# A two-layer attention and feed-forward kernel: ternary weights made and turned by DMA inside the first attention

## The chip, the cores and the metric
One Trainium2 chip, one core, written in Bass with the instruction order of every engine set by hand. The metric is device microseconds of one launch: before the change 2448.38 (median of three runs, 2447.18 to 2448.93).

## The reference
`x` is 4 x 256 x 512, the context 4 x 1601 x 512, all fp32. Four residual blocks, each on a row-normalised `x`:

```python
x = x + xattn0(layernorm(x), ctx)   # softmax((x Wq' + bq)(ctx Wk' + bk)' / sqrt(512)) @ ctx
x = x + ffn0(layernorm(x))          # bitlinear(relu(bitlinear(x, w_up))**2, w_down)
x = x + xattn1(layernorm(x), ctx)   # 32 query heads, 4 key/value heads of 128, over ctx and x
x = x + ffn1(layernorm(x))          # base projection plus two of 28 rank-8 experts
# bitlinear(x, w): x rounded to int8 by row; w to {-1, 0, 1} * s, s = mean(|clip(w, -1, 1)|) + 1e-5
#   ternary: round(clip(w / s)), that is (w > s/2) - (w < -s/2); w_up is 2048x512, w_down 512x2048
```

## The kernel before
Products that need fp32 accuracy are three fp16 ones: every operand is split into a high and a low half (ScalarE scales and rounds to fp16, VectorE subtracts), and `mm3` (L55) multiplies hi-hi, hi-lo and lo-hi. Each stage is one block; a block's end joins all engines.

**prepare (L201).** Loads and splits `Wq0`, `Wk0`, makes `M = Wq'Wk` on TensorE (`m_split`), splits `Wk1`, `Wv1`, the first batch's context (`natural_hi`, `natural_lo`: `ctx_raw` to `ctx_nat`) and takes the row moments of `x`. The context (13 row tiles, in cuts of 4, 4, 4 and 1) is turned by DMA transposes into `ctx_T` (`turn_context`, L166), all issued by SP.

**attention0 (L338).** A loop over four batches. TensorE's order in a batch: the *second* layer's context keys for head 0 and 1 (`keys`, eight cuts), between them the turned tokens and the four query cuts, and the column `cc`; scores of query tile 0; keys of head 2; scores of tile 1 with the transposes of tile 0's probabilities between; keys of head 3; attended product of tile 0 with the transposes of tile 1; attended product of tile 1; thirteen value tiles. Scores have one PSUM bank for each cut, transposes share two banks, everything else shares two more: a product waits until VectorE has split what lay two products earlier in its bank (`p_free`). ScalarE's `keys_hi`, `probs_hi`, `exps`, VectorE's `keys_lo` (`k_stage`), `probs_lo` (`probT`), `bias` (four row maxima at L616, then the softmax bias), `row_sum` and `attended` (`x_all`, L669) follow that order. SP stores finished keys and values to DRAM scratch.

Woven into the batch are two unrelated jobs. Sixteen pieces a batch of `Wq1` and `Wo1` (128x512) are loaded and stored by ScalarE's queue and split by ScalarE (L508) and VectorE (`weights_lo`, L610) to DRAM scratch for the second attention. And `magnitudes` (L646) clamps and sums 128x512 slices of `w_up` and `w_down`, four pairs a batch, for the ternary scale. VectorE's part from head 3's first keys on, in its own order:

```python
for g in range(NG):
    weights_lo(b, 8 + g)
    probs_lo(b, 1, (g,))
magnitudes(b, 1)
weights_lo(b, 12)
weights_lo(b, 13)
attended(b, 0)
row_sum(b, 1, chain)
weights_lo(b, 14)
weights_lo(b, 15)
attended(b, 1)
```

**ffn0 (L879).** A first block loads both weights again (2 x 4 MB), forms the scale from the summed parts by a product with ones, makes ternary values on VectorE (L944, L945), turns them on TensorE (L962, L973) and copies them to `up_T` and `down_T` on ScalarE (L985, L991). A second block runs the token loop: quantised tokens (L1121 on), up product, relu, quantised hidden row, turn, down product.

**attention1 (L1179) and ffn1 (L1664)** are not touched.

Of the kernel before, what the change touches and what calls it, by code (L numbers as in the profile page):

```python
# [5 lines left out]
fp32 = mybir.dt.float32  # L6
# [19 lines left out]
NFP = F // 128  # L26
# [78 lines left out]
def build(nc, x, ctx4, Wq0, bq0, Wk0, bk0, Wup, Wdn, Wq1, Wk1, Wv1, Wo1, baseW, gateW, loraA, loraB, out):  # L105
# [5 lines left out]
    with ExitStack() as keep:  # L111
# [14 lines left out]
        with ExitStack() as a:  # L126
# [5 lines left out]
                "ctx": a.enter_context(nc.sbuf_tensor("ctx_raw", [128, KT0, D], fp32)),  # L132
# [4 lines left out]
                "xln": a.enter_context(nc.sbuf_tensor("xln0", [128, QT, D], fp32)),  # L137
# [4 lines left out]
            }  # L142
            prepare(nc, ps, K, M, x, ctx4, Wq0, bq0, Wk0, bk0, Wk1, Wv1)
            attention0(nc, ps, K, M, ctx4, Wq1, Wo1, Wup, Wdn, k_scr, v_scr, wq_scr, wo_scr)
        ffn0(nc, ps, K, Wup, Wdn)
# [8 lines left out]
def load_context(sp, M, ctx4, b):  # L154
    for j, tiles in enumerate(CUT_TILES):
        if j < len(CUT_TILES) - 1:
            sp.dma_start(M["ctx"][:, tiles[0]:tiles[-1] + 1, :],
                         ctx4[b:b + 1, tiles[0] * 128:(tiles[-1] + 1) * 128, :].rearrange("a (t p) d -> p (a t) d", p=128)
                         ).then_inc(M["loaded"][j], 16)
        else:  # L160
            sp.dma_start(M["ctx"][0:REST, KT0 - 1, :],
                         ctx4[b:b + 1, (KT0 - 1) * 128:NC, :].rearrange("a p d -> p (a d)")
                         ).then_inc(M["loaded"][j], 16)
# [26 lines left out]
def natural_hi(nc, M, kt):  # L190
    r = context_rows(kt)
    nc.scalar.activation(M["nat"][0:r, 0, kt, :], M["ctx"][0:r, kt, :], ACT.Copy, scale=SX).then_inc(M["nat_hi"], 1)


def natural_lo(nc, M, kt):
    r = context_rows(kt)
    nc.vector.scalar_tensor_tensor(M["nat"][0:r, 1, kt, :], M["ctx"][0:r, kt, :], SX, M["nat"][0:r, 0, kt, :],
                                   ALU.mult, ALU.subtract).then_inc(M["nat_lo"], 1)


def prepare(nc, ps, K, M, x, ctx4, Wq0, bq0, Wk0, bk0, Wk1, Wv1):  # L201

    with ExitStack() as c:
# [6 lines left out]
        raw = sb("w_raw", [128, 4, DC, 512], fp32)  # L210
# [3 lines left out]
        s_w = [sem(f"p_w{i}") for i in range(4)]  # L214
# [4 lines left out]
        weights = (Wq0, Wk0, Wk1, Wv1)  # L219

        @block.sync
        def _(sp):
            for i in range(2):
                sp.dma_start(raw[:, i], weights[i].rearrange("(c p) n -> p c n", p=128)).then_inc(s_w[i], 16)
            load_context(sp, M, ctx4, 0)
            for j in range(2):
                turn_context(sp, M, 0, j)

        @block.gpsimd
        def _(pool):  # L230
# [5 lines left out]
            pool.wait_ge(s_id, 4)  # L236
# [8 lines left out]
        def _(act):  # L245
# [3 lines left out]
            def weight_hi(i):  # L249
                dst = (spl[:, 0, 0], spl[:, 1, 0], K["wk"][:, 0], K["wv"][:, 0])[i]  # L250
# [3 lines left out]
            def context_hi(cut):  # L254
                act.wait_ge(M["loaded"][cut], 16)
                for kt in CUT_TILES[cut]:
                    natural_hi(nc, M, kt)
# [4 lines left out]
            for i in (2, 3):  # L262
                act.dma_start(raw[:, i], weights[i].rearrange("(c p) n -> p c n", p=128)).then_inc(s_w[i], 16)
            act.wait_ge(s_id, 1)
            context_hi(0)
# [3 lines left out]
            context_hi(1)  # L269
            weight_hi(2)  # L270
            context_hi(2)
            context_hi(3)
            weight_hi(3)

        @block.vector
        def _(dve):

            def weight_lo(i):
                hi, lo = ((spl[:, 0, 0], spl[:, 0, 1]), (spl[:, 1, 0], spl[:, 1, 1]),
                          (K["wk"][:, 0], K["wk"][:, 1]), (K["wv"][:, 0], K["wv"][:, 1]))[i]  # L280
# [5 lines left out]
            def context_lo(cut):  # L286
                for kt in CUT_TILES[cut]:
# [5 lines left out]
            context_lo(0)  # L293
# [4 lines left out]
            context_lo(1)  # L298
# [3 lines left out]
            context_lo(2)  # L302
            context_lo(3)
# [11 lines left out]
            weight_lo(3)  # L315
# [22 lines left out]
def attention0(nc, ps, K, M, ctx4, Wq1, Wo1, Wup, Wdn, k_scr, v_scr, wq_scr, wo_scr):  # L338


    with ExitStack() as c:
# [7 lines left out]
        prob = sb("prob0", [128, NC], fp32)  # L349
        pT = sb("probT0", [128, 2, KT0, 128], fp16)  # L350
        kst = sb("k_stage", [128, 2, 2, NCP], fp16)
        vst = sb("v_stage", [128, KVH, KT0, 2, HD], fp16)
        xT = sb("xT0", [128, 2, DC, NTOK], fp16)
        q32 = sb("q32", [128, DC, NTOK], fp32)
# [3 lines left out]
        fraw = sb("fp_raw", [128, 2, 512], fp32)  # L358
# [21 lines left out]
        assert NFP == NB * KVH  # L380
# [4 lines left out]
        f_loaded, f_clamped, f_summed = sem("f_loaded"), sem("f_clamped"), sem("f_summed")  # L385
# [7 lines left out]
        k_stored, v_stored = [sem(f"k_stored{i}") for i in range(2)], sem("v_stored")  # L393
        w_hi, w_lo, padded = sem("w_hi"), sem("w_lo"), sem("padded")
# [27 lines left out]
        def piece(b, i):  # L422


            if i < 8:
                return Wq1[i // 2 * 128:(i // 2 + 1) * 128, bass.ds(b * 1024 + i % 2 * 512, 512)], wq_scr[bass.ds(b, 1), i]
            return Wo1[bass.ds(b * 1024 + (i - 8) * 128, 128), :], wo_scr[bass.ds(b, 1), i - 8]

        @block.sync
        def _(sp):  # L430
            def ffn_pieces(n):

                if n:
                    sp.wait_ge(f_summed, 2 * n)
                sp.dma_start(fraw[:, 0, :], Wup[n * 128:(n + 1) * 128, :]).then_inc(f_loaded, 16)
                sp.dma_start(fraw[:, 1, :], Wdn.rearrange("h (q n) -> (h q) n", n=512)[n * 128:(n + 1) * 128, :]
                             ).then_inc(f_loaded, 16)

            def batch(b):
                if b == 0:  # L440
                    for n in (2, 3):
                        turn_context(sp, M, 0, n)
                if b < NB - 1:
                    sp.wait_ge(M["nat_lo"], (b + 1) * KT0)
                    load_context(sp, M, ctx4, b + 1)
# [15 lines left out]
            def value_stores(b, k, t0, t1):  # L461
                sp.wait_ge(v_staged, b * len(VPARTS) + k + 1)
                for h in range(KVH):
                    sp.dma_start(v_scr[b, h, :, t0 * 2 * HD:t1 * 2 * HD],
                                 vst[:, h, t0:t1].rearrange("p t s n -> p (t s n)")).then_inc(v_stored, 16)
# [5 lines left out]
            sp.wait_ge(v_stored, 64 * KVH * (NB + 1))  # L471
            for s in w_stored:
                sp.wait_ge(s, 16 * (NP // 2 * NB + 1))

        @block.gpsimd
        def _(pool):

            nc.gpsimd.memset(kst[:, :, :, NC - 1:NCP], 0.0).then_inc(padded, 1)
            nc.gpsimd.memset(vst[:, :, KT0 - 1], 0.0).then_inc(padded, 1)

        @block.scalar
        def _(act):
# [3 lines left out]
            act.sem_inc(v_stored, 64 * KVH)  # L486
            for s in w_stored:
                act.sem_inc(s, 16)

            act.wait_ge(padded, 2)  # L490

            def load_piece(b, i):
                act.dma_start(wraw[:, i % 2, :], piece(b, i)[0]).then_inc(w_loaded[i % 2], 16)

            def store_piece(b, i):

                act.wait_ge(w_lo, b * NP + i + 1)
                act.dma_start(piece(b, i)[1].rearrange("a p n -> p (a n)"),
                              wspl[:, i % 2].rearrange("p s n -> p (s n)")).then_inc(w_stored[i % 2], 16)

            def weights_hi(b, i):
                if i:
                    store_piece(b, i - 1)
                if i + 1 < NP:
                    load_piece(b, i + 1)
                act.wait_ge(w_loaded[i % 2], 16 * (b * (NP // 2) + i // 2 + 1))
                act.wait_ge(w_stored[i % 2], 16 * (b * (NP // 2) + i // 2 + 1))
                nc.scalar.activation(wspl[:, i % 2, 0, :], wraw[:, i % 2, :], ACT.Copy, scale=SW).then_inc(w_hi, 1)  # L508
# [1384 lines left out]
```

## Time and profile before
| | us |
|---|---|
| median of the runs | 2448.38 |
| profiled execution, its own time | 2446.61 |
| its span (first to last instruction) | 2444.8 |
| prepare | 0 to 49.79 |
| first attention | 49.79 to 542.7 |
| ternary weights | 542.7 to 580.6 |
| feed-forward loop | 580.6 to 680.3 |
| second attention, last feed-forward | 680.3 to 2444.8 |

A stretch row gives its borders and length, then busy time and instruction count of TensorE (PE), its weight loads (PEld), VectorE (DVE), ScalarE (ACT) and GpSimd (POOL), the granted TensorE clock (1.00 is full speed), the DMA engines' busy share and GB/s. A timeline row gives start, duration, engine, line, operation, output and input tile, count, and in brackets the idle time before it with what ended it. `ACTq` and `SPq` are the queues from which a DMA is issued; the duration there is that of issuing.

### The profile page before, as it was taken

The numbers are of one execution on the slowest core, as the hardware profiler recorded it, in microseconds if no ns is written. First come the engines' busy times: TensorE is split into PE (matmuls) and PEld (weight loads), VectorE is DVE, ScalarE is ACT, GpSimd is POOL, SyncE is SP. The second block draws the span as 40 slices with busy tenths as digits, with TensorE's granted clock in tenths as the row PEclk, the third lists the DMA queues.
The fourth block names the chain that finished last, engine by engine and source line by source line (L and its number), as shares of the span: only waits on it lengthen the run. The fifth ranks groups of instructions, "written<-read, shape, count | busy, mean of one in ns | idle before, by whom it ended". The sixth has DMA issues, their size and how long they took to land. (4 is left out here: it accounts for less than half of the span.)

```text
span 2444.8 us, 41379 instructions
## 1 busy us (share of the span) xinstructions
PE 2258.7 (92%) x15248; PEld 1462.6 (60%) x15248; DVE 1777.0 (73%) x2743; ACT 1367.7 (56%) x2091; POOL 10.5 (0%) x20
## 2 busy tenths in 40 slices
PE   6999999975859999999899999999999989999978
PEld 3444444433337676776667676676666657667655
DVE  4454545448758887888788888788878878888866
ACT  3333333314446666666566666566666666666641
POOL 0000000000000000000000000000000000000000
PEclk8999999996979999999999999999999999999999
DMA  7566666542058999999999999999999998999981
GB/s 227 184 163 220 172 226 172 175 162 106 0 152 167 182 162 174 165 190 201 176 189 150 184 166 199 201 159 189 170 161 181 193 200 166 176 179 164 161 140 37
DMA packets 1133315, 411.96 MB, mean 169 GB/s; under 512 B 1074258, under 2 KB 1076306, under 8 KB 1132626
## 3 DMA queue, kind: packets, MB, share of 16 engines
q1 hardware_dynamic: 1111554, 371.77, 76.3%
q10 hardware_dynamic: 21584, 37.76, 4.6%
q8 instruction: 119, 1.95, 0.3%
q14 instruction: 58, 0.48, 0.1%
HBM read 98.52 MB, written 45.63 MB: 59 GB/s over the span
## 5 line engine op out<-in xcount | busy, mean ns | idle before, releaser
L1329 ACT ACTIVATE weights<-ps,row_max 128x1024 f32<-128x1024 f32 (+1 forms) x512 | 525.0, 1030 | 425.7 <-DVE row_max L1400 425.6
L1398 DVE TENSOR_REDUCE row_max<-ps 128x1 f32<-128x1024 f32 (+1 forms) x512 | 552.2, 1119 | 220.6 <-PE ps L59 208.2
L1379 DVE SCALAR_TENSOR_TENSOR weights<-weights,row_sum 128x1857 f16<-128x1857 f32 x256 | 549.9, 2148 | 27.1 <-ACT weights L1335 27.1
L1335 ACT ACTIVATE weights<-weights,row_sum 128x1857 f16<-128x1857 f32 x256 | 472.9, 1847 | 125.9 <-DMA weightsT<-weights 79.4
L57 PE MATMUL ps<-weightsT,values 128*128 128x256 f16 (+1 forms) x1920 | 523.6, 273 | 1.5 <-issue 1.5
L58 PE MATMUL ps<-weightsT,values 128*128 128x256 f16 (+1 forms) x1920 | 523.2, 272 | 0.3 <-issue 0.3
L59 PE MATMUL ps<-weightsT,values 128*128 128x256 f16 (+1 forms) x1920 | 523.3, 273 | 0.0
L57 PE MATMUL ps<-keys,qT 128*128 128x512 f16 (+1 forms) x1024 | 373.3, 365 | 35.7 <-ACT weights L1329 27.4
L58 PE MATMUL ps<-keys,qT 128*128 128x512 f16 (+1 forms) x1024 | 372.3, 364 | 0.0
L59 PE MATMUL ps<-keys,qT 128*128 128x512 f16 (+1 forms) x1024 | 371.8, 363 | 0.0
L57 PEld LDWEIGHTS ps<-weightsT,values 128*128 128x128 f16 (+1 forms) x1920 | 187.6, 98 | 28.2 <-issue 2.8
L58 PEld LDWEIGHTS ps<-weightsT,values 128*128 128x128 f16 (+1 forms) x1920 | 188.0, 98 | 26.1 <-issue 0.5
L59 PEld LDWEIGHTS ps<-weightsT,values 128*128 128x128 f16 (+1 forms) x1920 | 187.6, 98 | 22.0
L57 PEld LDWEIGHTS ps<-keys,qT 128*128 128x128 f16 x1024 | 100.3, 98 | 152.0 <-ACT weights L1329 25.7
L58 PEld LDWEIGHTS ps<-keys,qT 128*128 128x128 f16 x1024 | 101.3, 99 | 109.0 <-issue 4.9
L59 PEld LDWEIGHTS ps<-keys,qT 128*128 128x128 f16 x1024 | 100.4, 98 | 104.6 <-issue 4.6
L57 PE MATMUL ps<-xT,wq_s 128*128 (+1 forms) x512 | 140.2, 274 | 0.9 <-DVE values L1379 0.9
L58 PE MATMUL ps<-xT,wq_s 128*128 (+1 forms) x512 | 140.2, 274 | 0.0
L59 PE MATMUL ps<-xT,wq_s 128*128 (+1 forms) x512 | 140.0, 273 | 0.0
L610 DVE SCALAR_TENSOR_TENSOR wp_spl<-wp_raw,wp_spl 128x512 f16<-128x512 f32 x64 | 44.2, 690 | 93.0 <-ACT wp_spl L508 92.7
L57 PE MATMUL ps<-ctx_T,wk_split 128*128 128x512 f16 (+1 forms) x256 | 82.6, 342 | 26.2 <-DVE k_stage L610 14.5
L508 ACT ACTIVATE wp_spl<-wp_raw 128x512 f16<-128x512 f32 x64 | 40.3, 629 | 113.6 <-DMA wp_raw<-in_L_xattn_Wq_dram 43.6
(271 smaller groups left out, 3173.9 us busy)
## 6 DMA issues: line engine op xcount, KB each, us to landing
values<-v_scr SPq DMA_DIRECT2D x16, 832.0 KB, 5.9
k_scr<-k_stage SPq DMA_DIRECT2D x16, 801.0 KB, 6.2
keys<-k_scr SPq DMA_DIRECT2D x16, 801.0 KB, 6.3
ctx_raw<-in_ctx_dram SPq DMA_DIRECT2D x12, 1024.0 KB, 10.4
v_scr<-v_stage SPq DMA_DIRECT2D x48, 256.0 KB, 2.9
wp_raw<-in_L_xattn_Wq_dram ACTq DMA_DIRECT2D x32, 256.0 KB, 5.0
wq_scr<-wp_spl ACTq DMA_DIRECT2D x32, 256.0 KB, 4.2
wp_raw<-in_L_xattn_Wo_dram ACTq DMA_DIRECT2D x32, 256.0 KB, 2.8
```

The source lines that it names most:

```text
L57: nc.tensor.matmul(out, a[0], b[0], start=start, stop=False)
L58: nc.tensor.matmul(out, a[0], b[1], start=False, stop=False)
L59: return nc.tensor.matmul(out, a[1], b[0], start=False, stop=stop)
L508: nc.scalar.activation(wspl[:, i % 2, 0, :], wraw[:, i % 2, :], ACT.Copy, scale=SW).then_inc(w_hi, 1)
L610: nc.vector.scalar_tensor_tensor(dst, src, scale, hi, ALU.mult, ALU.subtract).then_inc(done, 1)
L1329: nc.scalar.activation(sc[:, q, o:o + w], scores_half(f), ACT.Exp, bias=mx[:, q, 2:3], scale=1.0 / (SQ * SX), accum_out=rs[:, q, f:f + 1]) ...
L1335: nc.scalar.activation(hl[:, q, 0, 0:NK], sc[:, q, :], ACT.Copy, scale=rs[:, q, 3:4]).then_inc(h_done, 1)
L1379: nc.vector.scalar_tensor_tensor(dst, src, scale, hi, ALU.mult, ALU.subtract).then_inc(done, 1)
L1398: last = nc.vector.reduce_max(mx[:, q, f:f + 1], scores_half(f), AX.X)
```

## The change
- **Weight pieces to GpSimd.** All 64 pieces of `Wq1` and `Wo1` are loaded, scaled (twice: to fp16 and, in place, in fp32), subtracted and stored by GpSimd alone, in a queue of its own. ScalarE and VectorE lose them.
- **Ternary weights inside the attention.** Pieces are now 128x1024. In batches 0 and 1 `magnitudes` sums `w_up` and `w_down`, eight pieces a batch. At the start of batch 2 the scale is formed (the product with ones joins the `cc` bank) and in batches 2 and 3 `ternary` makes eight pieces each of `w_up` and `w_down`; SP turns them by DMA transposes into `up_T` and `down_T`, between its key stores. The first block of `ffn0` is gone; its statistics lead the token loop's block.
- **Rings.** `ctx_raw` shrinks from 13 to 8 tile slots: cuts 2 and 3 are loaded after `natural_lo` of cuts 0 and 1. `v_stage` shrinks to two parts of four tiles: ScalarE waits at tiles 0, 4, 8 and 12 for the stores of the part that it overwrites. `down_T` takes the memory of `ctx_raw`; `xln` and `q32` lie in `prob`.
- **Maxima per 512.** Each score cut signals for itself, and VectorE takes its maximum (`maximum`) as soon as it is done; only the last is left in `bias`.
- **prepare.** Context splits of tiles 4 to 11 stand between the four `m_split` passes; `Wv1`'s split moves to the start of the first attention's block. Batches 2 and 3 are written out instead of looped.

```diff
 # VectorE, one batch
+            def batch(b, more, ffn, sums=False):
...
-                weights_lo(b, 0)
+                if not sums:
+                    ffn(b, 0)
                 for i in range(DC):
                     query_lo(b, i)
...
-                        weights_lo(b, 1)
+                if not sums:
+                    ffn(b, 1)
...
                 dve.wait_ge(p_ready, p_at(b, "c", 0))
+                if sums:
+                    thresholds(pbank(n))
...
                 keys_lo(b, 1, (3,))
-                weights_lo(b, 2)
-                weights_lo(b, 3)
+                if sums:
+                    ffn(b, 0)
+                    ffn(b, 1)
+                maximum(b, 0, 0)
+                maximum(b, 0, 1)
+                maximum(b, 0, 2)
                 bias(b, 0, 2, chain)
                 keys_lo(b, 2, (1, 2, 3))
-                magnitudes(b, 0)
+                ffn(b, 2)
                 for g in range(NG):
-                    weights_lo(b, 4 + g)
+                    if g < NG - 1:
+                        maximum(b, 1, g)
                     probs_lo(b, 0, (g,))
+                    if g == 1:
+                        ffn(b, 3)
                 row_sum(b, 0, chain)
                 bias(b, 1, 3, chain)
                 keys_lo(b, 3, (1, 2, 3))
+                ffn(b, 4)
...
                 attended(b, 0)
+                ffn(b, 5)
                 row_sum(b, 1, chain)
-                weights_lo(b, 14)
-                weights_lo(b, 15)
+                ffn(b, 6)
                 attended(b, 1)
+                ffn(b, 7)
 # SP, one batch (ffn_weights: in batches 2 and 3 turn piece n once it is made, then load piece n + 2)
+                ffn_piece(b, 0)
+                ffn_piece(b, 1)
...
+                ffn_weights(b, 0)
+                ffn_weights(b, 1)
+                key_store(b, 0)
+                key_store(b, 1)
+                ffn_weights(b, 2)
+                key_store(b, 2)
+                ffn_weights(b, 3)
+                ffn_weights(b, 4)
+                key_store(b, 3)
+                ffn_weights(b, 5)
+                ffn_weights(b, 6)
+                ffn_weights(b, 7)
 # VectorE, the ternary values
+                nc.vector.tensor_scalar(fgt[:, :], fraw[:, n % 2, :], tot[:, i, 3:4], None, ALU.is_lt).then_inc(f_half, 1)
...
+                nc.vector.scalar_tensor_tensor(tern[:, n % 2, :], fraw[:, n % 2, :], tot[:, i, 2:3], fgt[:, :],
+                                               ALU.is_gt, ALU.subtract).then_inc(f_used, 1)
 # GpSimd, piece n of 64
+                nc.gpsimd.tensor_scalar(wspl[:, s, 0, :], wraw[:, s, :], SW, None, ALU.mult).then_inc(w_hi, 1)
+                pool.wait_ge(w_hi, n + 1)
+                nc.gpsimd.tensor_scalar(wraw[:, s, :], wraw[:, s, :], SW, None, ALU.mult).then_inc(w_scaled, 1)
+                pool.wait_ge(w_scaled, n + 1)
+                nc.gpsimd.tensor_tensor(wspl[:, s, 1, :], wraw[:, s, :], wspl[:, s, 0, :], ALU.subtract).then_inc(w_lo, 1)
+                if n + 2 < NB * NP:
+                    load_piece(n + 2)
+                pool.wait_ge(w_lo, n + 1)
+                pool.dma_start(piece(n)[1], wspl[:, s].rearrange("p s n -> p (s n)")).then_inc(w_stored[s], 16)
```

## Rows read from the trace of the kernel before

**Rows 1.** Stretches: borders, length, busy by engine, clock, DMA, as explained above.
```profile
49.79:542.70 492.91, 448.94 (x2512) 222.87 (x2512) 233.36 (x445) 173.04 (x355) 0.00 (x0) 0.98 0.60 183
542.70:580.60 37.90, 16.06 (x132) 13.92 (x132) 30.86 (x38) 16.52 (x32) 2.08 (x3) 0.50 0.58 222
680.30:2444.80 1764.50, 1691.82 (x12068) 1171.69 (x12068) 1415.16 (x2068) 1116.60 (x1610) 3.73 (x4) 0.98 0.92 171
```
**Rows 2.** TensorE's waits, first attention: total us, times, longest.
```profile
PE ps L57 <- DVE k_stage L610: 18.9, 13, 3.2
...
PE ps L57 <- DVE x_all L669: 7.9, 4, 2.5
PE ps L57 <- DVE probT L610: 7.8, 4, 2.0
```
**Rows 3.** Timeline of TensorE, batch 2 (which starts near 296 us).
```profile
320.45 0.20 PE L57 MATMUL ps<-ctx_T,wk_split 128*128 128x65 f16 x1 [0.42 <-DVE cc L699]
...
355.87 0.39 PE L57 MATMUL ps<-ctx_T,wk_split 128*128 128x512 f16 x1 [3.23 <-DVE k_stage L610]
```
**Rows 4.** Timeline of ScalarE and VectorE, batch 2.
```profile
344.31 0.37 ACTq L498 DMA_DIRECT2D wq_scr<-wp_spl  x1
...
348.38 0.63 ACT L508 ACTIVATE wp_spl<-wp_raw 128x512 f16<-128x512 f32 x1 [3.81 <-DMA wp_raw<-in_L_xattn_Wq_dram]
...
352.98 2.02 DVE L616 TENSOR_REDUCE mx<-ps 128x1 f32<-128x512 f32 x4
...
384.45 0.69 DVE L610 SCALAR_TENSOR_TENSOR wp_spl<-wp_raw,wp_spl 128x512 f16<-128x512 f32 x1 [1.16 <-ACT wp_spl L508]
```
**Rows 5.** Timeline of VectorE around the ternary block.
```profile
546.18 0.17 DVE L97 TENSOR_TENSOR yhf<-yhf 128x8 f32<-128x8 f32 x1
...
580.60 1.00 DVE L1121 TENSOR_SCALAR xlnf<-x_all,mvf,yhf 128x512 f32<-128x512 f32 x2 [3.08 <-PEq L896]
```
**Rows 6.** Stretch: the first ten microseconds of the token loop.
```profile
580.00:590.00 10.00, 4.40 (x18) 2.03 (x19) 5.29 (x16) 2.19 (x5) 0.00 (x0) 0.53 0.00 0
```
**Rows 7.** Groups of VectorE: busy us, mean ns, idle before.
```profile
L610 DVE SCALAR_TENSOR_TENSOR wp_spl<-wp_raw,wp_spl 128x512 f16<-128x512 f32 x64 | 44.2, 690 | 93.0 <-ACT wp_spl L508 92.7
...
L655 DVE TENSOR_REDUCE ffn_part<-fp_raw 128x512 f32 (+1 forms) x32 | 20.3, 675 | 0.0
...
L945 DVE SCALAR_TENSOR_TENSOR ffn_tern<-ffn_raw,tot,ffn_gt 128x2048 bf16<-128x2048 f32 x8 | 18.8, 2351 | 0.3
...
L652 DVE TENSOR_SCALAR fp_raw<-fp_raw 128x512 f32<-128x512 f32 x32 | 12.1, 419 | 0.8 <-DVE k_stage L610 0.7
...
L944 DVE TENSOR_SCALAR ffn_gt<-ffn_raw,tot 128x2048 bf16<-128x2048 f32 x8 | 10.2, 1281 | 1.6 <-DMA ffn_raw<-in_L_ffn_w_up_dram 1.5
```
**Rows 8.** Group of ScalarE: the weight pieces.
```profile
L508 ACT ACTIVATE wp_spl<-wp_raw 128x512 f16<-128x512 f32 x64 | 40.3, 629 | 113.6 <-DMA wp_raw<-in_L_xattn_Wq_dram 43.6 <-DMA wp_raw<-in_L_xattn_Wo_dram 37.4 <-issue 25.4
```
**Rows 9.** Timeline of SP's queue, end of batch 0 (value tiles 138 to 174 us).
```profile
161.28 6.64 SPq L171 DMA_TRANSPOSE ctx_T<-ctx_nat  x2
...
178.38 9.35 SPq L171 DMA_TRANSPOSE ctx_T<-ctx_nat  x4
187.77 4.69 SPq L464 DMA_DIRECT2D v_scr<-v_stage  x8
```
**Rows 10.** DMA issues: size of each, median us to landing.
```profile
k_scr<-k_stage SPq DMA_DIRECT2D x16, 801.0 KB, 6.2
...
fp_raw<-in_L_ffn_w_up_dram SPq DMA_DIRECT2D x16, 256.0 KB, 2.8
```
**Rows 11.** Timeline of GpSimd.
```profile
542.86 0.29 POOL L923 CAST id_b<-id 128x128 bf16<-128x128 f16 x1
543.83 1.64 POOL L926 TENSOR_TENSOR yhf<-vef,mhalf 128x8 f32<-128x8 f32 x1 [0.68 <-DVE vef L91]
```
**Rows 12.** Timelines of VectorE and TensorE, end of the preparation.
```profile
46.08 2.28 DVE L282 SCALAR_TENSOR_TENSOR wv_split<-w_raw,wv_split 128x2048 f16<-128x2048 f32 x1
...
49.79 0.60 PE L57 MATMUL ps<-ctx_T,wk_split 128*128 128x512 f16 x1 [9.66 <-PEq L756]
```

More of the change, by code:

```diff
@@ L25 @@
 FC = F // 128
-NFP = F // 128
+NFP = F * D // (128 * 1024)
+CTX_SLOTS = 8
 KVH = 4
@@ L213, in prepare @@
         wb32 = sb("wb32", [128, DC], fp32)
-        s_w = [sem(f"p_w{i}") for i in range(4)]
+        s_w = [sem(f"p_w{i}") for i in range(3)]
         s_var, s_pow, s_ch = sem("p_var"), sem("p_pow"), sem("p_ch")
@@ L224, in _ @@
                 sp.dma_start(raw[:, i], weights[i].rearrange("(c p) n -> p c n", p=128)).then_inc(s_w[i], 16)
-            load_context(sp, M, ctx4, 0)
+            for j in range(2):
+                load_context(sp, M, ctx4, 0, j)
+            load_context_rest(sp, M, ctx4, 0)
             for j in range(2):
@@ L284, in weight_lo, with context_lo @@
                                                ALU.mult, ALU.subtract).then_inc(s_lo, 1)
-            def context_lo(cut):
-                for kt in CUT_TILES[cut]:
+            def context_lo(*tiles):
+                for kt in tiles:
                     dve.wait_ge(M["nat_hi"], kt + 1)
@@ L485, in _ @@
                 act.sem_inc(s, 16)
[L486 to L508, printed above, removed]
+            for s in v_stored:
+                act.sem_inc(s, 32 * KVH)
+            act.wait_ge(padded, 1)
             def exps(b, q, some):
@@ L651, in magnitudes, with totals, thresholds @@
+            def totals():
+                dve.wait_ge(f_used, 2 * NFP)
                 for i in range(2):
-                    nc.vector.tensor_scalar(fraw[:, i, :], fraw[:, i, :], 1.0, -1.0, ALU.min, ALU.max).then_inc(f_clamped, 1)
+                    last = nc.vector.reduce_sum(tot[:, i, 0:1], K["part"][:, i, :], AX.X)
+                last.then_inc(f_total, 1)
+            def thresholds(bank):
                 for i in range(2):
-                    dve.wait_ge(f_clamped, 2 * n + i + 1)
@@ L655, in magnitudes @@
-                    nc.vector.tensor_reduce(K["part"][:, i, bass.ds(n, 1)], fraw[:, i, :], AX.X, ALU.add,
-                                            apply_absolute_value=True).then_inc(f_summed, 1)
+                    last = nc.vector.tensor_scalar(tot[:, i, 1:2], bank[:, 4 + i:5 + i], 1.0 / (F * D), EPS, ALU.mult, ALU.add)
+                last.then_inc(f_totalled, 1)
+                dve.wait_ge(f_totalled, 1)
+                for i in range(2):
+                    nc.vector.tensor_scalar(tot[:, i, 2:3], tot[:, i, 1:2], 0.5, None, ALU.mult)
+                    last = nc.vector.tensor_scalar(tot[:, i, 3:4], tot[:, i, 1:2], -0.5, None, ALU.mult)
@@ L746, in batch @@
                 assert chain.n == CH, chain.n
-            with dve.Fori(0, NB - 1) as b:
-                batch(b, True)
-            batch(NB - 1, False)
+            dve.wait_ge(wv_hi, 1)
+            lo(K["wv"][:, 1].rearrange("p c n -> p (c n)"), M["wv_raw"][:, :, :].rearrange("p c n -> p (c n)"), SW,
+               K["wv"][:, 0].rearrange("p c n -> p (c n)"), wv_lo)
+            with dve.Fori(0, 2) as b:
+                batch(b, True, magnitudes)
+            batch(2, True, ternary, sums=True)
+            batch(NB - 1, False, ternary)
         @block.tensor
@@ L822, in query, with batch @@
                 last.then_inc(p_ready, 1)
-            with pe.Fori(0, NB) as b:
+            def batch(b, sums=False):
                 keys(b, 0, (0,))
@@ L850, in _ @@
                                    [M["wb"][:, s, j:j + 1] for s in range(2)], j == 0, j == DC - 1)
+                if sums:
+                    pe.wait_ge(f_total, 1)
+                    last = nc.tensor.matmul(out[:, 4:6], M["ones"][:, 0:1].to_broadcast([128, 128]),
+                                            tot[:, :, 0:1].rearrange("p a c -> p (a c)"), start=True, stop=True)
                 last.then_inc(p_ready, 1)
@@ L876, in _, with ffn0 @@
                     last.then_inc(p_ready, 1)
-def ffn0(nc, ps, K, Wup, Wdn):
+            with pe.Fori(0, 2) as b:
+                batch(b)
+            batch(2, sums=True)
+            batch(NB - 1)
+def ffn0(nc, ps, K, M):
     with ExitStack() as c:
```

331 lines of the change are left out of this document (146 added, 185 removed).

## The prediction, made before the changed kernel was run
> **What bounds the kernel now.** I read the table of stretches first [rows 1]. The second attention, from 680.3 us, takes 1764.5 us with TensorE busy 1691.8, and the change leaves its instructions alone. The four parts ahead of it are where the change works: weight preparation to 49.79 us, the first attention to 542.7, the ternary-weight block to 580.6, the feed-forward loop to 680.3. The first attention is TensorE's: 448.9 of 492.9 us busy at a granted clock of 0.98. The ternary block is not: TensorE is busy 16 of 38 us at half clock, and VectorE 30.9.
>
> Then the waits of TensorE in the first attention [rows 2]: 18.9 us in 13 waits for VectorE's `k_stage`, 7.8 in four for `probT`, 7.9 in four for `x_all`. These 34.6 us are most of TensorE's idle 44.0; some 4 us more are the drain of the last tile, the rest the short waits between. I take 38 us, 9.5 a batch, as what the order of VectorE and ScalarE costs. Batch 2 shows the largest [rows 3]: 3.23 us within head 3's keys. The `probT` waits are the four starts of a second attended product, the `x_all` waits the four second value tiles, both about 2 us each. Last, what made VectorE late there [rows 4]. ScalarE stood 3.81 us for a `wp_raw` transfer with a finished transpose behind it; VectorE then had weight pieces and four maxima (2.02 us) ahead of head 3's first key split, and at 384.45 one more piece, the last of two, directly ahead of `x_all`.
>
> **The ternary block goes.** What stays of it is the statistics chain, over at 546.18 + 0.17 = 546.35 us; the feed-forward's own tokens start at 580.60 [rows 5]. Eight thresholds of 1.28 and eight ternary passes of 2.35 us lie between, and a join. The token work can now follow directly: -34.3 us. The half clock (0.50 through the block, rows 1) costs nothing extra: it was still 0.53 in 580 to 590 us, so the loop's first products ran slow already [rows 6].
>
> **The same work inside the first attention.** VectorE loses 64 piece splits of 0.69 us (44.2) and, per pair of 512-wide slices, a clamp of 0.42 and a sum of 0.68 each [rows 7]. A 1024-wide magnitude piece is about 0.7 + 1.2 = 1.9 us, a ternary piece, half of the 2048-wide rows, (1.28 + 2.35)/2 = 1.8. Eight a batch make about 15 us, against 11.0 + 8.8 = 19.8 before, so VectorE's sum falls by some 5 us a batch. Position decides, not the sum. ScalarE loses 16 pieces a batch of 0.63 us and its waits for transfers, 43.6 + 37.4 us in all [rows 8].
>
> I replayed a batch with the new order from the durations in rows 3, 4 and 7. Three maxima now run under the scores, so the bias of query tile 1 is ready some 4 us earlier, in spite of one ternary piece between; head 3's keys run through. About 0.9 us is left before each attended product (a key split behind the exponentials, the last probability split), and `x_all` is taken in time. That leaves 1.8 of 9.5 us a batch: -30.9 us for four batches.
>
> Against it stand new delays, all in the same batch:
> - **Piece 1 ahead of `cc`.** VectorE now runs a 1.9 us piece between the last query split and `cc`, and TensorE needs `cc`'s bank for the next keys, where it waited only 0.42 [rows 3]. Three batches at 1.9 and batch 2 (thresholds only) at 0.8: +6.4. Bounds 0 and 8.
> - **Piece 0's transfer.** SP issues it only after the previous batch's transposes and value stores. Its four-transpose group took 9.35 and the eight stores 4.69 us [rows 9]; placed at the value tiles that release them, the chain ends about 12 us into the next batch, and with 2.8 us of landing [rows 10] the piece arrives 3 us or more after VectorE wants it. Slack absorbs most of it: +1.2 in two batches, +2.4. Bounds 0 and 10.
> - **Batch 2's key stores.** SP passes two turned pieces, each waiting for a ternary pass, before it stores head 0's keys, and that store takes 6.2 us to land [rows 10]. ScalarE needs the buffer for head 2: late by 2.8 us, +2.5. Bounds 0 and 6.
> - **Value ring.** ScalarE may start value tile 8 only when part 0 is stored. In SP's order that part follows a transposed cut (6.64 us to issue) and lands, by this order and the rows 9, about 25 us into the value tiles, just when TensorE's bank runs out: +1 in three batches, +3. Bounds 0 and 12. The smaller raw context has its loads in the same SP order and enough lead.
> - **Ternary piece 7** waits for its load behind a transpose: +1.
> - **GpSimd beside VectorE.** No row shows both at work. I take +5 (1.2 a batch); bounds 0 and 20, the latter from 16 small or two-input VectorE operations a batch on the way to the bias or the scores, each held 0.3 us.
>
> Together +20.3, so the first attention nets -10.6 us.
>
> **GpSimd** takes the 64 pieces: three operations, a load and a store each. Its nearest rows are a cast of 128x128 in 0.29 us and a power on 128x8 in 1.64 [rows 11]. From below, VectorE's 0.69 for each operation and ScalarE's 0.37 us to issue a transfer [rows 4] give 3 x 0.69 + 2 x 0.37 = 2.8 us a piece. From above, the power row's 1.64 as a fixed part on top of the cast's 0.29 x 4 gives 2.8 an operation, 8.4 plus the issues, 9.2 a piece. I take the cast's slope, 1.2 us for each one-input and twice that for the two-input operation, 4.6, plus 0.7 of issue, 5.3: 64 pieces end near 390 us, under TensorE's work. The cover is gone at (542 - 10 - 50)/64 = 7.5 us a piece.
> The Trainium skill (GPSIMD Engine Reference, Performance versus the Vector engine) gives a two-input add of 2048 columns as 4497 ns; an estimate from it is 1.1 us for 512 columns, and the sum would come out the same, with GpSimd further from the bound. No run here shows it.
>
> **Preparation.** The last split of `wv` (2.28 us, ending 48.4) leaves the block, and TensorE starts 1.4 us after it [rows 12]; in its new place it is hidden behind the first key products, whose first split VectorE owes only after twelve matmuls at half clock. Context splits now fill VectorE's idle spots between the four `m_split` passes. Against that, cut 2's load waits for four splits and is issued near 19 us, with other transfers still in flight, instead of at the start. If it lands near 29 us, VectorE ends 2.7 us earlier; I take -2.5, bounds -4.5 and +3. Cuts 0 and 1 are turned 6 us later but are not needed before 47.
>
> **Sum.** -34.3 - 10.6 - 2.5 = -47.4, so the profiled execution's 2446.61 us becomes 2399. The median shown, 2448.38, is 1.8 above that execution; I name 2400.
>
> **The rivals.**
> 1. *All gaps close and the new delays hide* (SP runs ahead, `cc`'s delay sits in slack). First attention -30.9, preparation -4.5: 2446.6 - 34.3 - 35.4 = 2377. For it: VectorE is busy only 233 of 493 us [rows 1]. Against it: the wait of TensorE for `cc` in batch 2 shows that this bank has no slack.
> 2. *The first attention gives nothing.* VectorE is held by GpSimd: sixteen short operations a batch stand on the way to the bias and the scores, and with 15 us more than I took for this and a late context load (+3 in place of -2.5) the time is 2399 + 15 + 5.5 = 2420. No row speaks for or against. The Trainium skill (SBUF — State Buffer, Who interferes with whom) says that a VectorE instruction with two SBUF inputs, or in a two-port mode, and a GpSimd instruction that reads SBUF exclude each other for the whole instruction; by that rule this rival is live, and this trace, in which GpSimd is idle through the first attention, cannot test it.
> 3. *GpSimd becomes the bound* (slower). The block's end joins all engines, so with p us a piece it ends at about 52 + 64p. The change pays nothing once this is 34 + 2.5 us past 542.7, at p = 8.2; at the upper bound of 9.2 it ends at 641, and the time is 2446.6 - 34.3 + 98 = 2510. For it: the power row, a slow load chain (ScalarE waited 81 us for its loads, rows 8). Against it: the cast row, and loads issued two pieces ahead.
> 4. *The DMA turning does not fit under the attention*: sixteen transposes half the size of the context's. At 2.3 to 3.3 us each to issue, halved, they take SP some 25 us over two batches; if each held the key or value stores, 10 us more: 2410, inside the forecast's own range.
>
> **Chances.** Forecast with rival 4, 2385 to 2412: 0.52. Rival 1: 0.15. Rival 2: 0.21. GpSimd between 7.5 and 8.2 us a piece, faster still but by less: 0.03. Rival 3: 0.09. The range 2374 to 2421 reaches to rivals 1 and 2 and leaves out GpSimd and the tails of the others, about 0.2. Within 0.2% (5 us, what a measurement of this kernel can tell from none) only the edge of GpSimd's case: 0.02. Faster 0.90, slower 0.08.
>
> **What would show it.** Feed-forward tokens about 4 us after the block starts. TensorE's waits for `x_all` gone and head 3's gap gone; a new wait of about 2 us for `cc` in batches 0, 1 and 3. ScalarE waiting for `k_scr` stores in batch 2 and for `v_scr` stores at tile 8. GpSimd finishing well before the last value tile. If GpSimd's last store ends the first attention, or that stretch is not shorter than 492.9 us, the step named above has failed.

## The result and the profile after

| | before | after |
|---|---|---|
| median, us | 2448.28 (6 runs, 2443.48 to 2448.93) | 2431.12 (6 runs, 2418.76 to 2437.47) |
| ratio, 95% interval | | 0.9932 (0.9915 to 0.995) |
| prepare | 49.8 | 45.4 |
| first attention, to `ffn0`'s statistics | 492.9 | 518.5 |
| `ffn0`, with the ternary block before | 137.6 | 103.9 |
| the rest | 1764.5 | 1761.4 |

Faster by 0.7%, where 2% was forecast; 2431 lies above the forecast's range. Two stretches went about as forecast (-4.4 and -33.7 us). The rest, whose instructions are the same, is 3.1 us shorter in this execution; that is no effect of the change, since over kernels 1 to 4 and 7 to 10 below this stretch and `ffn0` together, with the same instructions each time, take between 1862.9 and 1869.8 us. The first attention, forecast 10.6 us shorter, is 25.6 longer. These are the stretches of the changed kernel, in the order and columns of [rows 1]:

```profile
0.00:45.39 45.39, 22.80 (x120) 16.02 (x121) 25.23 (x48) 17.04 (x22) 4.57 (x14) 0.84 0.86 258
45.39:563.87 518.48, 458.08 (x2514) 227.89 (x2514) 234.84 (x391) 135.94 (x292) 350.35 (x321) 0.94 0.70 199
563.87:667.76 103.89, 74.91 (x409) 35.84 (x416) 71.75 (x158) 43.45 (x72) 1.96 (x2) 0.89 0.00 0
667.76:2429.20 1761.44, 1687.67 (x12068) 1169.28 (x12068) 1415.39 (x2068) 1116.53 (x1610) 3.74 (x4) 0.98 0.93 171
```

In the second line TensorE is idle 518.5 - 458.1 = 60.4 us, against 44.0 in [rows 1], and busy 458.1 us, against 448.9, for two matmuls more. The clock column tells why: 0.94, against 0.98. So +16.4 us are waits (new ones less those that closed), and +9.1 are slow products, which stand behind the new waits.

TensorE's waits in the first attention, as in [rows 2]:

```profile
PE ps L58 <- DVE v_stage L662: 26.8, 4, 12.9
PE ps L58 <- DVE k_stage L662: 14.1, 7, 3.9
PE ps L58 <- DVE cc L783: 8.5, 4, 2.7
...
PE ps L58 <- DVE probT L662: 3.5, 4, 0.9
```

`x_all` is gone from the list and `probT` has halved, as forecast. The first line is new: four waits at the value tiles, 26.8 us. The longest shows the whole path. First SP's queue, batch 1, then ScalarE, then TensorE:

```profile
271.01 0.38 SPq L166 DMA_DIRECT2D ctx_raw<-in_ctx_dram  x1
271.49 13.21 SPq L186 DMA_TRANSPOSE ctx_T<-ctx_nat  x2
284.76 2.16 SPq L520 DMA_DIRECT2D v_scr<-v_stage  x4
286.96 0.57 SPq L170 DMA_DIRECT2D ctx_raw<-in_ctx_dram  x1
287.65 14.86 SPq L186 DMA_TRANSPOSE ctx_T<-ctx_nat  x2
...
295.88 0.60 ACT L645 ACTIVATE v_stage<-ps 128x512 f16<-128x512 f32 x1 [15.56 <-DMA v_scr<-v_stage]
...
297.26 0.61 PE L58 MATMUL ps<-wv_split,ctx_T 128*128 128x512 f16 x1 [12.91 <-DVE v_stage L662]
...
302.43 0.38 PE L59 MATMUL ps<-wv_split,ctx_T 128*128 128x512 f16 x1
```

Two transposes that took SP 6.64 us to issue in [rows 9] take 13.21 here, and the stores of part 0 stand behind them. ScalarE stops 15.56 us for those stores at value tile 8, and TensorE 12.91 for VectorE behind ScalarE (the row names VectorE, the nearest; the cause is two steps back). A matmul takes 0.61 us just after the stop and 0.38 two value tiles later. Over 293 to 305 us the granted clock is 0.68, a mix of its two levels (1.2 GHz up to the rows of 0.63 us, which end at 300.65, 2.4 GHz after them), while the DMA engines' share is 1.03 (read it as full; the view's figure can pass 1):

```profile
293.00:305.00 12.00, 7.74 (x28) 3.28 (x29) 5.10 (x8) 3.88 (x8) 6.15 (x7) 0.68 1.03 146
```

The other new waits have these rows. Piece 1 holds `cc` (batch 0, TensorE behind VectorE); piece 0 of batch 1 is late; head 0's keys of batch 2 are stored behind two turned pieces, and ScalarE waits:

```profile
71.29 1.22 DVE L701 TENSOR_REDUCE ffn_part<-fp_raw 128x1024 f32 x1
72.42 0.21 DVE L783 TENSOR_SCALAR cc<-ps,c 128x2 f32<-128x2 f32 x1
...
189.95 1.00 DVE L699 TENSOR_SCALAR fp_raw<-fp_raw 128x1024 f32<-128x1024 f32 x1 [6.95 <-DMA fp_raw<-in_L_ffn_w_down_dram]
...
342.55 1.08 SPq L480 DMA_DIRECT2D k_scr<-k_stage  x2
...
350.15 0.60 ACT L584 ACTIVATE k_stage<-ps 128x512 f16<-128x512 f32 x1 [15.16 <-DMA k_scr<-k_stage]
```

GpSimd's groups (busy us, mean ns, idle before) show a piece of 1.55 + 1.54 + 1.21 + 0.63 + 0.56 = 5.5 us. With its waits a piece takes 5.8 us at first (49.79 to 55.62) and 6.3 on average, and the last store is issued at 452:

```profile
L549 POOL TENSOR_SCALAR wp_spl<-wp_raw 128x512 f16<-128x512 f32 x64 | 99.2, 1549 | 24.1 <-DMA wq_scr<-wp_spl 12.7 <-DMA wo_scr<-wp_spl 3.8 <-DMA wp_raw<-in_L_xattn_Wq_dram 3.8
L551 POOL TENSOR_SCALAR wp_raw<-wp_raw 128x512 f32<-128x512 f32 x64 | 98.3, 1536 | 5.3
L553 POOL TENSOR_TENSOR wp_spl<-wp_raw,wp_spl 128x512 f16<-128x512 f32 x64 | 77.4, 1209 | 5.4
```

### The profile page after: what moved, and what is told of

It reads as the page before. It is cut to its first block and busy times, and to the rows that moved or that the text cites. A ratio compares the mean times of both kernels' runs of the same rounds, so it can differ in the third digit from the quotient of the medians.

```text
span 2429.2 us, 40691 instructions
## 1 busy us (share of the span) xinstructions
PE 2243.5 (92%) x15111; PEld 1449.0 (60%) x15118; DVE 1747.2 (72%) x2663; ACT 1313.0 (54%) x1995; POOL 360.6 (15%) x339
## 5 line engine op out<-in xcount | busy, mean ns | idle before, releaser
L58 PE MATMUL ps<-keys,qT 128*128 128x512 f16 (+1 forms) x1024 | 372.5, 364 | 36.4 <-ACT weights L1336 27.4
L645 ACT ACTIVATE v_stage<-ps 128x512 f16<-128x512 f32 (+1 forms) x52 | 31.0, 596 | 158.5 <-PE ps L60 121.1
L662 DVE SCALAR_TENSOR_TENSOR v_stage<-ps,v_stage 128x512 f16<-128x512 f32 (+1 forms) x52 | 35.8, 689 | 94.5 <-ACT v_stage L645 94.5
```

The source lines that it names most:

```text
L58: nc.tensor.matmul(out, a[0], b[0], start=start, stop=False)
L645: nc.scalar.activation(vst[0:rows(kt), kt // 4 % 2, :, kt % 4, 1, :], pbank(pj["v", kt])[0:rows(kt), :].rearrange("p (h n) -> p h n", h=KV ...
L662: nc.vector.scalar_tensor_tensor(dst, src, scale, hi, ALU.mult, ALU.subtract).then_inc(done, 1)
```

## The experiments

The question: why do the value tiles wait? **Traffic**: GpSimd's 256 KB loads and stores share the DMA engines with SP's transposes. **Order**: SP turns cuts 0 and 1 ahead of storing the value parts. **GpSimd itself**: its instructions hold VectorE. A fourth possible cause is in none of the expectations below: the smaller `ctx_raw` puts a 1 MB **context load** half a microsecond ahead of the first two transposes (271.01 above); no kernel takes it out alone, and number 4 comes back to it. Each table row gives the median and range in us, the ratio to the kernel before with its interval, and TensorE's waits in the first attention by what it waited for (blank where there was none). Every figure of waits is of one profiled execution.

| kernel | us | ratio | v_stage | k_stage | cc | ctx_T |
|---|---|---|---|---|---|---|
| the change | 2431.1 | 0.9932 | 26.8 | 14.1 | 8.5 | |
| 1 stores first | 2428.0 (2422.9 to 2428.5) | 0.9908 (0.9877 to 0.9938) | 2.5 | 26.0 | 8.5 | 12.0 |
| 2 GpSimd paused | 2407.9 (2405.6 to 2409.0) | 0.9829 (0.98 to 0.9858) | 8.6 | 12.9 | 8.8 | |
| 3 `cc` first | 2425.2 (2413.6 to 2430.2) | 0.9893 (0.9851 to 0.9934) | 25.5 | 15.8 | 2.5 | |
| 4 no piece traffic | 2403.1 (2399.1 to 2404.2) | 0.9817 (0.9799 to 0.9835) | 8.4 | 7.8 | 9.3 | |
| 9 four orders | 2400.3 (2397.2 to 2405.0) | 0.9808 (0.9774 to 0.9841) | 2.1 | 6.2 | 2.4 | 12.7 |
| 7 paused, three orders | 2388.3 (2384.0 to 2391.5) | 0.976 (0.9741 to 0.9779) | 8.7 | 4.6 | 2.3 | |
| 8 paused, four orders | 2374.7 (2373.7 to 2376.4) | 0.97 (0.9681 to 0.9718) | 0 | 4.6 | 2.3 | 1.0 |
| 10 as 8, maxima joined | 2374.2 (2373.0 to 2374.9) | 0.9696 (0.9665 to 0.9727) | 0 | 4.5 | 2.4 | 0 |
| 5 before, pieces on GpSimd | 2453.0 (2442.0 to 2467.3) | 1.0024 (0.9999 to 1.005) | 0.8 | 4.5 | 1.8 | 22.5 |
| 6 before, pieces paused | 2428.1 (2425.2 to 2433.5) | 0.9914 (0.9894 to 0.9933) | | 5.3 | 3.6 | 4.4 |

**1. SP stores the value parts first.**
```diff
                     if kt in (5, 9):
                         value_stores(b, kt // 9, *VPARTS[kt // 9])
+                        if b < NB - 1:
+                            turn_context(sp, M, b + 1, kt // 9)
-                    if b < NB - 1 and (kt % 4 == 3 or kt == KT0 - 1):
+                    if b < NB - 1 and kt in (11, KT0 - 1):
```


> Only SP's order in the value tiles differs: parts 0 and 1 of the values are stored before the context cuts 0 and 1 are turned, not behind them. Order theory (the ring stalls because the stores stand behind two transposes that take 9.7 to 13.2 us to issue): TensorE's waits for v_stage fall from 26.8 us to under 3, the half clock after them goes too (about 5 us), the time is about 2400 us. Traffic theory (GpSimd's transfers and the context load keep the DMA engines so full that any store is late): v_stage waits stay above 10 us, the time is 2415 or more.

Measured: `v_stage` falls to 2.5 us, and next to nothing is won: the median is 3 us lower, within the change's own range, and the first attention takes 517.6 us against 518.5. The time reappears as waits for `ctx_T` and `k_stage` (both behind SP's queue now):

```profile
PE ps L58 <- DVE k_stage L663: 26.0, 7, 9.6
PE ps L58 <- DMA ctx_T<-ctx_nat: 12.0, 4, 8.6
```

The order says who waits; that the queue is too slow for all it holds, it doesn't say. Order alone is refuted (it forecast 2400 us), and so is the traffic theory's sign that any store would be late.

**2. GpSimd pauses.**
```diff
                 s = n % 2
+                if n in (15, 30, 45):
+                    pool.wait_ge(p_ready, p_at(n // 15 - 1, "v", 11))
```


> GpSimd stops before pieces 15, 30 and 45 until value tile 11 of batches 0, 1 and 2 is done, so that it moves nothing while the context is turned; all else is the changed kernel. Traffic theory: the first two transposes are issued in 6.6 us again as before the change, v_stage waits fall under 5 us in all, the time is about 2405. Order theory: the transposes are somewhat faster but the stores still stand behind them and the context load, waits of 2 to 5 us a batch remain (10 or more in all), the time is about 2417.

Measured: 23 us less than the change, `v_stage` 8.6 instead of 26.8, and the first two transposes of batch 1 issued in 8.3 us instead of 13.2. The traffic theory's time came (2405), its other signs only in part: it gave under 5 us of waits and 6.6 us of issuing. And a pause takes away GpSimd's arithmetic as well as its traffic, so number 4 separates them.

**3. `cc` ahead of piece 1.**
```diff
-                if not sums:
-                    ffn(b, 1)
...
                 if sums:
                     ffn(b, 0)
-                    ffn(b, 1)
+                ffn(b, 1)
```


> VectorE takes its ternary or magnitude piece 1 after cc and the last cuts of keys 0 and 1, not ahead of cc. Theory (the piece holds cc's bank, and the stop also costs TensorE its clock for some microseconds): the waits for cc fall from 8.5 us to about 1.7, the scores after them run in 8.3 us again (now 9.4, 9.8, 10.9), together -10 us, about 2421. Rival (the piece only moves the wait on to the maxima or the key stores): 2429 to 2433, with new waits for k_stage in head 2's keys.

Measured: `cc` 8.5 to 2.5 us, as the mechanism says. The time's range (17 us wide) overlaps the change's own, so its worth in the whole isn't settled by this kernel alone; in the profiled executions the first attention is 5.7 us shorter (512.8), about the wait that went.

**4. GpSimd computes, but moves next to nothing.**
```diff
-                pool.dma_start(wraw[:, n % 2, :], piece(n)[0]).then_inc(w_loaded[n % 2], 16)
+                pool.dma_start(wraw[:, n % 2, 0:8], piece(n)[0][:, 0:8]).then_inc(w_loaded[n % 2], 16)
...
-                pool.dma_start(piece(n)[1], wspl[:, s].rearrange("p s n -> p (s n)")).then_inc(w_stored[s], 16)
+                pool.dma_start(piece(n)[1][:, 0:8], wspl[:, s, 0, 0:8]).then_inc(w_stored[s], 16)
```


> The changed kernel with every arithmetic instruction of GpSimd kept, but each of its 64 loads and stores cut to 8 of 512 columns while the batches 0 to 2 run (the weights are not used: zeros take their place; the full stores come after batch 2's value tiles, so batch 3 and the end of the block are to be read with care). Traffic theory (the 512 KB a piece that GpSimd moves slow SP's two transposes and the stores behind them): TensorE's waits for v_stage in batches 0 to 2 fall from 5.7, 15.6 and 5.5 us to those of the paused kernel or less (under 9 together), and the first two transposes of a batch issue in 8 to 10 us instead of 9.7 to 13.2. Rival, GpSimd's instructions themselves (a shared port of VectorE, late splits): the waits stay above 20 us, since the instructions still run. Rival, the ring alone: above 20 us too. Time: 2405 to 2425 by the first, with the late stores in batch 3 included.

This kernel leaves out 504 of every 512 columns of the pieces, so it doesn't compute the reference. Its late stores fall into batch 3; up to 412 us, in batches 0 to 2, `v_stage` is 7.5 us of the 8.4 below.

Measured: GpSimd is as busy beside the value tiles as in the change, and the waits fall as with the pause. The stretch 135 to 165 us, first the change, then this kernel:

```profile
135.00:165.00 30.00, 24.33 (x106) 10.53 (x104) 12.59 (x18) 9.37 (x18) 27.32 (x26) 0.89 0.85 234
```
```profile
135.00:165.00 30.00, 27.50 (x120) 11.95 (x119) 14.54 (x22) 11.05 (x20) 27.41 (x25) 0.94 0.73 181
```
```profile
PE ps L58 <- DVE cc L795: 9.3, 4, 2.8
PE ps L58 <- DVE v_stage L674: 8.4, 4, 3.2
PE ps L58 <- DVE k_stage L674: 7.8, 6, 2.7
```

GpSimd busy 27.32 and 27.41 us; DMA share 0.85 and 0.73. Batch 1's first two transposes issue in 8.40 us:

```profile
143.65 7.86 SPq L186 DMA_TRANSPOSE ctx_T<-ctx_nat  x2
...
264.20 8.40 SPq L186 DMA_TRANSPOSE ctx_T<-ctx_nat  x2
```

So GpSimd's traffic is the cause of some 18 us of the waits, and its instructions are not. The Trainium skill (Trainium Kernel Development and Optimization, Key Constraints) says that transfers issued from SP, ScalarE and GpSimd all run on the same 16 DMA engines and interleave, so that another queue saves only the issuing; this trace agrees, with 13.21 us against 8.40 for the same two transposes on SP's queue.

Not back to the kernel before, though. What the first two transposes of the next batch's context take SP to issue, batches 0, 1 and 2:

| | no context load ahead | 1 MB context load 0.5 us ahead |
|---|---|---|
| GpSimd moves nothing, or next to nothing, beside them | before: 6.64, 5.06, 5.41; kernel 6: 6.33, 5.43, 5.21 | kernel 4: 7.86, 8.40, 7.96; kernel 2: 9.64, 8.30, 7.45 |
| GpSimd's pieces beside them | kernel 5: 8.22, 7.39, 7.60 | the change: 9.75, 13.21, 9.67 |

(In kernel 2's batch 0 GpSimd's last load and store had been issued 2 us before.) The kernels of the left column issue two weight loads of 256 KB there instead. Beside either the context load or the pieces the transposes take some 2 to 3 us more, and beside both 3 to 8. How much of TensorE's waits is the context load's isn't shown: no kernel moves it.

**5. The kernel before, with only its 64 pieces on GpSimd**, and **6. the same with the pause.**
```diff
+                nc.gpsimd.tensor_scalar(wspl[:, s, 0, :], wraw[:, s, :], SW, None, ALU.mult).then_inc(w_hi, 1)
...
-                    weights_hi(b, 4 + g)
...
-                    weights_lo(b, 4 + g)
```
(All 64 calls of ScalarE and of VectorE go; the new lines are the GpSimd loop of the change.)

> The kernel before with one part of the change alone: the 64 weight pieces on GpSimd. Theory of the prediction's replay (ScalarE's waits for loads and VectorE's piece splits made TensorE late, GpSimd does not disturb): the waits for x_all (7.9 us) go, those for probT halve (7.8 to about 4), those for k_stage fall from 18.9 to about 8, the first attention is about 20 us shorter, 2427. Rival (GpSimd holds VectorE or its transfers slow the key stores and context turns): under 8 us gained, 2440 or more.

> The kernel before with only the 64 weight pieces on GpSimd, and GpSimd resting before pieces 15, 30 and 45 until value tile 11 of batches 0, 1 and 2. Traffic theory: without the pause this gave 2453 us, with TensorE waiting 22.5 us for the turned context; with it those waits go (under 8 us), the waits for k_stage and probT stay at 4.5 and 3.4 us, and the kernel takes 2420 to 2432, that is 16 to 28 below before. Rival (the turned context is late for another reason, such as ScalarE and VectorE reaching the natural context later): the waits for ctx_T stay above 15 us and the time above 2440.

Measured: the pieces' move cures what [rows 2] show (`k_stage` 18.9 to 4.5, `probT` 7.8 to 3.4, `x_all` gone) and gains nothing, since TensorE now waits for the turned context:

```profile
PE ps L57 <- DMA ctx_T<-ctx_nat: 22.5, 6, 8.0
...
PE ps L57 <- DVE k_stage L600: 4.5, 4, 1.2
PE ps L57 <- DVE probT L600: 3.4, 4, 0.8
```

With the pause:

```profile
PE ps L57 <- DVE k_stage L602: 5.3, 6, 1.3
PE ps L57 <- DMA ctx_T<-ctx_nat: 4.4, 3, 2.1
```

and 25 us come free (of the first attention 22.4). There is no value ring and no raw context ring in these two: the same traffic finds another victim, whatever stands last in SP's queue.

**7. Paused, with three orders**: `cc` as in 3, batch 2's key stores ahead of its first turned piece, the next batch's pieces 0 and 1 loaded ahead of the value tiles. **8. The same with SP's stores first.**
```diff
-                ffn_weights(b, 0)
-                ffn_weights(b, 1)
+                if b != 2:
+                    ffn_weights(b, 0)
                 key_store(b, 0)
                 key_store(b, 1)
+                if b == 2:
+                    ffn_weights(b, 0)
+                ffn_weights(b, 1)
...
+                if b < NB - 1:
+                    ffn_piece(b + 1, 0)
+                    ffn_piece(b + 1, 1)
                 for kt in range(KT0):
```


> The changed kernel with the pause of GpSimd (2407.9 alone), VectorE's piece 1 behind the column cc, batch 2's key stores ahead of its first turned piece, and pieces 0 and 1 of the next batch loaded ahead of the value tiles; SP's order within the value tiles as in the change. Each removes a wait of its own: cc 8.8 to 2.5, k_stage 12.9 to about 6. Theory (the waits are independent): 2393 to 2402. Rival (what is cleared turns up elsewhere, as with stores first; two more loads beside the transposes make v_stage or ctx_T late): 2403 to 2412.

> As the kernel with the pause and the three orders, and SP's stores of the value parts 0 and 1 ahead of turning cuts 0 and 1. Theory (with GpSimd at rest the transposes are quick enough that their being later costs nothing): v_stage waits of 8.6 fall below 3, ctx_T waits stay under 3, time 2388 to 2398, below the one with SP's order of the change. Rival (the last cuts are turned too late again, as with stores first alone: ctx_T 12, k_stage 26): 2400 to 2412, above it.

Measured: 2388.3, then 2374.7, both better than expected. "Stores first" is worth 3 us on the change and 13.6 here (of the first attention 0.9 and 11.7): the six transposes behind the stores take 15.07 us to issue, where number 1's six took 26.27, and now end in time. Whether the pause or the three other orders make it so isn't separated: with all four orders and no pause (kernel 9) the same six take 19.39 us, and three orders without the pause weren't run. First kernel 8, then kernel 1:

```profile
256.78 5.85 SPq L186 DMA_TRANSPOSE ctx_T<-ctx_nat  x2
266.05 15.07 SPq L186 DMA_TRANSPOSE ctx_T<-ctx_nat  x6
```
```profile
278.95 13.18 SPq L186 DMA_TRANSPOSE ctx_T<-ctx_nat  x2
...
295.22 26.27 SPq L186 DMA_TRANSPOSE ctx_T<-ctx_nat  x6
```

What TensorE still waits for, and its clock, in kernel 8:

```profile
PE ps L58 <- DVE k_stage L672: 4.6, 4, 1.2
PE ps L58 <- DVE probT L672: 3.5, 4, 0.9
...
PE ps L58 <- DVE cc L790: 2.3, 4, 1.0
...
PE ps L58 <- DMA ctx_T<-ctx_nat: 1.0, 1, 1.0
```
```profile
45.10:500.00 454.90, 442.48 (x2514) 223.10 (x2514) 238.53 (x389) 135.91 (x291) 346.26 (x317) 0.99 0.78 223
```

The same 2514 matmuls are busy 442.5 us where the change had 458.1, at a clock of 0.99 instead of 0.94: closing gaps gives the gaps back and 15.6 us of slow products besides. GpSimd has no lead left here: its last piece's store is issued at 503.3 us, behind the last matmul (500.1), where the change had it at 451.5 of 557.1.

**9. The four orders without the pause.**


> The kernel with all four orders (value parts stored before cuts 0 and 1 are turned, piece 1 behind cc, batch 2's key stores first, pieces 0 and 1 early) but GpSimd never at rest. Traffic theory: the orders are worth what they gave beside a resting GpSimd (2407.9 to 2374.7, that is 33 us) less the stores-first part, which GpSimd's traffic spoils (ctx_T and k_stage waits of some 12 and 20 us come back): 2408 to 2418. Rival (orders and pause are independent, the pause being worth its 23 us here too): 2395 to 2401. Rival (the orders alone do it, GpSimd's traffic costs nothing once the queue is in order): 2375 to 2382.

Measured: 2400.3. The pause is worth 25.7 us here and 23.2 on the change: independent, as one rival had it. The lead theory was wrong in its sum and half right on where the rest is: of `k_stage`'s 20 us only 6.2 come, but `ctx_T` waits of 12.7 us remain, 9.0 of them at batch 3's first keys, whose context two transposes turned in 17.58 us.

**10. Maxima joined again** (kernel 8 with the four maxima behind the last score cut).
```diff
-                chain(maximum(b, q, 3))
+                dve.wait_ge(s_ready, 4 * (b * QT + q) + 4)
+                for j in range(3):
+                    maximum(b, q, j)
+                chain(maximum(b, q, 3))
```


> The paused kernel with the four orders (2374.7), but all four row maxima of a query tile taken inside the bias after its last score cut, as before the change. If the maxima per 512 carry part of the gain, ScalarE's exponentials start about 3 x 0.6 = 1.8 us later in each of 8 tiles; TensorE has 8.9 us of keys beside the first tile's and is held only where probabilities are turned: 2376 to 2392, with TensorE waits for probT or prob beside the 4 x 0.9 us of now. Rival (hidden behind the keys): 2373 to 2376, TensorE's waits unchanged.

Measured: 2374.2 against 2374.7, no difference, as the rival had it. With the pieces off VectorE the maxima per 512 carry nothing. Not tried, for want of memory: the change with the whole value stage of 13 tiles. Nor was the context load moved away from the transposes.

## Why the prediction was wrong

- **The ternary block** (-34.3): measured -33.7. **Preparation** (-2.5, bounds -4.5 and +3): -4.4.
- **Gaps that close** (1.8 of 9.5 us a batch left, 7.2 in all): right in kind. What is left before the attended products is 1.24, 1.24, 1.05, 1.05 for `k_stage` and four of 0.85 to 0.89 for `probT`, 8.0 in all. The reason was half right: the pieces' leaving does it (kernel 5), the per-512 maxima do not (kernel 10). And there were not 38 us to close: the three waits of [rows 2] are 34.6, and the prediction's "some 4 us" of drain was 6.5 (this row's gap begins at 536.16, the stretch ends at 542.70), so 26.6 us closed instead of 30.9:

```profile
543.07 0.99 PE L953 MATMUL ps<-tot,ones 128*128 128x1 f32 x4 [6.91 <-DVE tot L932]
```

- **Piece 1 ahead of `cc`** (+6.4): 8.5 us of waits, 6.8 more than before. Right, and kernel 3 takes 6.0 of it away.
- **Piece 0's transfer** (+2.4): gaps of 3.9 and 2.0 us in batches 1 and 3. (The 2.8 us of landing were read from a row of 256 KB; these loads are of 512 KB and take 4.9 to 5.6.) **Batch 2's key stores** (+2.5): 3.6. Both mechanisms right, sizes within their bounds.
- **Value ring (+3, bounds 0 to 12): the failed step.** Measured 26.8 us. The mechanism was named: ScalarE waits at tile 8 for a store that follows a transposed cut on SP's queue. The size rested on "6.64 us to issue", from rows in which GpSimd moves nothing. With GpSimd's loads and stores beside them and a context load just ahead the two transposes take 9.75, 13.21 and 9.67 us. Kernels 2 and 4 put 18 of the 26.8 us down to GpSimd's traffic; the other 8.6 go with SP's order (8.7 in kernel 7, 0 in kernel 8). The prediction had costed GpSimd's engine time and its hold on VectorE, and nowhere when its 33.5 MB (64 pieces of 256 KB in and out) would move. They are no more bytes than before, but before they stood in ScalarE's order, which issued none of them over the value tiles and the first two pairs of transposes (batch 0):

```profile
142.71 0.37 ACTq L498 DMA_DIRECT2D wo_scr<-wp_spl  x1
...
175.17 0.37 ACTq L493 DMA_DIRECT2D wp_raw<-in_L_xattn_Wq_dram  x1
```

And the DMA engines had no room there: [rows 1] gave their share as 0.60 on the average of the stretch, but beside the transposes of the kernel before it was already 1.04, with TensorE never waiting:

```profile
160.00:182.00 22.00, 22.00 (x107) 10.66 (x106) 14.06 (x25) 9.13 (x17) 0.00 (x0) 1.00 1.04 232
```

The raw context ring, which the prediction passed over with "enough lead" and no price, put its load into the same place. The half clock was also priced into the ternary block only: TensorE has ten stops of 2 us and more, and nine of them are followed by products at 1.2 GHz (0.63 us a matmul, against 0.38), some 9 us that no term held. One of the prediction's own signs of failure came: the stretch is not shorter than 492.9 us.
- **GpSimd beside VectorE** (+5, bounds 0 and 20; rival 2): TensorE loses nothing that shows. In kernel 4 GpSimd is as busy and 18 us of waits go. The Trainium skill (SBUF — State Buffer, Who interferes with whom) has the two exclude each other in two-port modes. The trace agrees in kind: VectorE's 128x1024 clamp took 0.67 to 1.04 us in the change and 0.67 to 1.64 in kernel 8, and its `ctx_nat` subtraction of 128x512, 0.68 on average before (up to 300 us), took 0.80 in the change and 0.87 in kernel 4, where the waits nevertheless fell. No kernel takes GpSimd's instructions out of the whole attention; what they can still cost TensorE is bounded by the 11.4 us of waits left in kernel 8. Rival 2's 2420 is nearer the result than the forecast, by a mechanism that these runs don't bear out.
- **GpSimd's piece** (5.3 us): 5.5 of work, 6.3 with its waits, the end at 452 us where 390 was given. That 5.3 is so near is partly luck: it took 1.2, 1.2 and 2.4 us for the three operations and 0.7 for issuing, and they are 1.55, 1.54, 1.21 and 1.2. Rival 3 didn't come. **Rival 4**, the DMA turning: a ternary transpose issues in 1.2 to 1.9 us in the change, the last two of a batch in 7.5 together; what they held up is the 3.6 us of batch 2's key stores.

In the sum: the ring is 23.8 us over its term, slow products 9, the drain at the end 0.2 (6.7 us, before 6.5), piece 0 and the key stores 4.6 together, the gaps 4.3 and `cc` 0.4, and 6 us set aside for GpSimd and the last piece were not needed: +36.4, where the first attention missed by 36.2.

## What to carry to other kernels

A side job's transfers go when its engine's order lets them. Moved to an idle engine, the same bytes leave at any time, also where they had never been: look up the DMA share of the stretch in which a queue is on the path, not the average, and pace the job to stay out of there (here one wait, three times: 23 us), as long as it has lead to spare. A duration read for a transpose or a store holds only beside the traffic of its row. And one order can be worth next to nothing alone and a good deal among others: SP's stores first gave 3 us on the change and 13.6 on kernel 7.

## What the runs showed of the hardware

- GpSimd's one-input scaling of 128x512 (1.54 to 1.55 us on average) is slower than its two-input subtraction of the same size (1.21).
- Two transposes of a context cut take SP 4.80 (kernel 7) to 17.58 us (kernel 9) to issue, by what else moves; SP, not only the data, is held for that time.
- Sixteen ternary transposes and all but the last of 64 weight pieces fit under an attention that keeps TensorE busy 442 of 455 us, with the DMA engines' share at 0.78 (kernel 8).
